# Eight transformer phases on two token groups: the order of steps on each engine from merged stage numbers to a written table

**Profiler page.** The page is one execution under the profiler, slowest core; times in us unless marked ns, Lnnn a source line. Parts: engine busy times, 40 slices in busy tenths (PEclk is TensorE's granted clock), DMA queues, the critical chain, the costliest instruction groups (busy, mean ns, idle before and its releaser), DMA issues.

```text
span 317.9 us, 4890 instructions; the slowest of 8 cores (309.9 to 317.9 us)
## 1 busy us (share of the span) xinstructions
PE 254.8 (80%) x1742; PEld 186.3 (59%) x1742; DVE 205.7 (65%) x654; ACT 113.9 (36%) x265; POOL 110.4 (35%) x163
## 2 busy tenths in 40 slices
PE   1774879999798997999988998898589977775473
PEld 1343548767566875578766876776357743553172
DVE  5693697445959479776878767583637572784254
ACT  1534225333435322452234322543135214640431
POOL 3662102646327255260615253620244142202200
PEclk9978599999979999999999999999858977895858
DMA  7980005980055000770021000000000000000000
GB/s 180 324 272 3 0 4 135 281 299 0 3 123 145 2 0 1 203 287 2 0 78 57 2 1 0 2 2 0 0 1 3 0 1 2 0 0 18 0 2 17
DMA packets 6088, 19.47 MB, mean 61 GB/s; under 512 B 1600, under 2 KB 2544, under 8 KB 5680
## 3 DMA queue, kind: packets, MB, share of 16 engines
q1 hardware_dynamic: 6064, 19.16, 20.5%
HBM read 18.81 MB, written 0.34 MB: 60 GB/s over the span
## 4 chain that ended last, share of the span: by engine, by line
PE 41%; DVE 25%; issue 19%; ACT 8%; POOL 6%; DMA 1%; POOLq 0%; DVEq 0%; ACTq 0%
PE ps L1560 6%; PE ps L1561 5%; PE ps L1575 5%; PE ps L1883 3%; DVE work L1663 3%; DVE work L1656 3%; PE ps L759 2%; PE ps L768 2%; PE ps L612 2%; DVE attn L878 2%; ACT attn L829 2%; POOL work L1646 1%; POOL expert_rstd L587 1%; DVE expert_yt L570 1%; ACT attn L834 1%
## 5 line engine op out<-in xcount | busy, mean ns | idle before, releaser
L1646 POOL TENSOR_TENSOR work<-work 128x256 f32<-128x256 f32 x64 | 46.0, 743 | 54.2 <-DMA work<-c_scratch 34.1
L1656 DVE SCALAR_TENSOR_TENSOR work<-work,ps 128x256 f32<-128x256 f32 x88 | 36.6, 415 | 38.9 <-ACT work L1617 38.5
L1617 ACT ACTIVATE work<-ps 128x256 f32<-128x256 f32 x88 | 33.5, 381 | 61.0 <-PE ps L1561 60.7
L1575 PE MATMUL ps<-work,raw 128*128 128x256 f32 x176 | 51.8, 389 | 2.8 <-POOL work L1646 2.4
L1560 PE MATMUL ps<-yT_expert,raw 128*128 128x256 f32 x144 | 46.7, 407 | 0.0
L1561 PE MATMUL ps<-yT_expert,raw 128*128 128x256 f32 x144 | 44.7, 393 | 0.0
L1663 DVE SCALAR_TENSOR_TENSOR work<-work,ps 128x256 f32<-128x256 f32 x88 | 36.8, 418 | 2.4
L1575 PEld LDWEIGHTS ps<-work,raw 128*128 128x128 f32 x176 | 30.8, 190 | 9.3 <-POOL work L1646 4.5
L1561 PEld LDWEIGHTS ps<-yT_expert,raw 128*128 128x128 f32 x144 | 28.7, 199 | 4.4
L1560 PEld LDWEIGHTS ps<-yT_expert,raw 128*128 128x128 f32 x144 | 25.6, 200 | 8.6 <-issue 5.8
L587 POOL TENSOR_TENSOR expert_rstd<-expert_rstd,minus_half 128x2 f32<-128x2 f32 x10 | 7.0, 705 | 60.6 <-DVE expert_rstd L566 60.0
(11 more groups left out here) (237 smaller groups left out, 464.5 us busy)
## 6 DMA issues: line engine op xcount, KB each, us to landing
work<-c_scratch SPq DMA_DIRECT2D x16, 256.0 KB, 7.1
raw<-in_experts SPq DMA_DIRECT2D x3, 1152.0 KB, 14.9
raw<-in_experts SPq DMA_DIRECT2D x4, 768.0 KB, 9.8
work<-c_scratch SPq DMA_DIRECT2D x4, 512.0 KB, 5.7
raw<-in_experts SPq DMA_DIRECT2D x2, 960.0 KB, 12.8
w_x<-in_w_x SPq DMA_DIRECT2D x1, 896.0 KB, 16.0
w_c<-in_w_c SPq DMA_DIRECT2D x1, 576.0 KB, 8.6
raw<-in_experts_up SPq DMA_DIRECT2D x1, 512.0 KB, 11.5
```

The source lines that it names most:

```text
L1575: nc.tensor.matmul(d_bank[:, 0:GC], weight(K, p, j, 2), V.prod[chunk_number(p, g, j) % PRODS], start=j == 0, stop=j == J - 1).then_inc(K.d ...
L1617: act.activation(V.th[n % 3], K.bank[up_bank(p, g, j)][:, 0:GC], ACT.Tanh, scale=0.5).then_inc(K.th_ready.sem, 1)
L1646: pool.tensor_tensor(prod, prod, V.c[:, r, :], ALU.mult).then_inc(K.hid_made.sem, 1)
L1656: dve.scalar_tensor_tensor(out=V.gate[n % 2], in0=V.th[n % 3], scalar=1.0, in1=bank[:, 0:GC], op0=ALU.add, op1=ALU.mult).then_inc(K.gate_m ...
```

**Starting point.**

| what | value |
|---|---|
| median of 3 runs | 319.04 us (315.63 to 319.71) |
| the profiled execution, its own time | 319.66 us |
| its span on the slowest core (core 1) | 317.9 us |
| spans of the 8 cores | 309.9 to 317.9 us |
| mean granted TensorE clock, core 1 / all cores | 0.906 / 0.906 to 0.936 |
| busy: TensorE (PE) | 254.8 us, 80% |
| busy: VectorE (DVE) | 205.7 us, 65% |
| busy: ScalarE (ACT) | 113.9 us, 36% |
| busy: GpSimd (POOL) | 110.4 us, 35% |
| chain that ended last, by engine | PE 41%, DVE 25%, issue 19%, ACT 8%, POOL 6% |
| DMA engines, mean busy share | 20.5% |

**Computes.**

```python
for layer in range(4):
    # A0, A1: 16 heads of 8; A2: 8 heads of 64; A3: 2 heads of 64 with a key mask
    x = x + tanh(g_xattn[layer]) * xattn[layer](layernorm(x), ctx_768)
    # F0: 32 experts (6 of them per token, in 4 of 8 expert groups) + shared
    # F1: 8 experts of 256 (2 per token) + shared; F2: 8 experts of 128 (2) + shared
    # F3: 4 experts of 256, with layer norms inside
    x = x + tanh(g_ffn[layer]) * experts[layer](layernorm(x))
```

**Patch.** Steps no longer yield numbers. Each engine has a written table of words: `name*n` runs the next n steps of the program `name`. `A0.1` is attention phase A0 of group 1; `front`, `up`, `down` are parts of an expert phase on TensorE, `gate` its tanh or its gate and product, `scale` GpSimd's part; `norm` is the layer norm at the head of a stage; `keysA2`, `keysA3` are the keys and values of the later attentions, made from the context inside phase F0 as before. The steps themselves hold the same computing instructions. Some steps get waits that make their order with respect to other programs explicit. A table's order need not be the one that the numbers gave: F0's first down step stands after the 4th up step in it, where the numbers put it after the 10th.

```diff
-START = {(A0, 0): 0, (A0, 1): 12, (A1, 0): 33, (A1, 1): 50, (A2, 0): 68.3, (A2, 1): 86.5, (A3, 0): 98, (A3, 1): 115.4,
-         (F0, 0): 10.5, (F0, 1): 27, (F1, 0): 45, (F1, 1): 62, (F2, 0): 79, (F2, 1): 97.2, (F3, 0): 113, (F3, 1): 128}
-LOOP = {(F0, 0): 13.2, (F0, 1): 30.3, (F1, 0): 47.6, (F1, 1): 65.8, (F2, 0): 86.3, (F2, 1): 103.4}
-CONTEXT, EARLY = 23, -11
+TENSOR_ORDER = """
+keysA0 A0.0 keysA0*2 A0.0*3 keysA1 A0.0*4 keysA1 frontF0.0*2 upF0.0 A0.1 upF0.0 A0.1 upF0.0 A0.1 upF0.0 A0.1 frontF0.0
+A0.1 downF0.0 upF0.0*3 A0.1 upF0.0*2 A0.1 downF0.0*2 upF0.0 A0.1 upF0.0 downF0.0 upF0.0 downF0.0*2 upF0.0 keysA2*6
+downF0.0 upF0.0*2 downF0.0 keysA2 upF0.0 frontF0.1 upF0.0 frontF0.1 keysA2 downF0.0*2 upF0.1*2 keysA3 downF0.0*7
+upF0.1 downF0.0 keysA3 frontF0.1 upF0.1 keysA3 upF0.1*2 A1.0 upF0.1 A1.0 upF0.1 A1.0*2 downF0.1 upF0.1*2 downF0.1 A1.0
+upF0.1 downF0.1 A1.0*2 upF0.1 downF0.1 A1.0 upF0.1 A1.0*2 downF0.1*3 A1.0 upF0.1 A1.0 upF0.1 downF0.1*2 upF0.1*2
+frontF1.0 downF0.1*2 frontF1.0 downF0.1 upF1.0*2 downF0.1*5 upF1.0 downF0.1 upF1.0 frontF1.0 upF1.0*2 A1.1 upF1.0 A1.1
+upF1.0 A1.1*2 downF1.0 upF1.0 downF1.0*2 upF1.0 downF1.0 A1.1 downF1.0*2 upF1.0 downF1.0 A1.1*2 upF1.0 A1.1 upF1.0
+A1.1*2 upF1.0 downF1.0 A1.1 upF1.0 A1.1 downF1.0 upF1.0 downF1.0*2 upF1.0*2 frontF1.1 downF1.0*2 frontF1.1 downF1.0
+upF1.1*2 downF1.0*4 upF1.1 downF1.0 upF1.1 frontF1.1 upF1.1 downF1.1 A2.0 upF1.1 A2.0*2 upF1.1 A2.0*2 upF1.1 downF1.1
+upF1.1 downF1.1 A2.0 upF1.1 downF1.1 A2.0*2 upF1.1 A2.0*2 upF1.1 A2.0*2 upF1.1 A2.0 downF1.1*2 upF1.1*3 frontF2.0
+upF1.1 frontF2.0 downF1.1*5 upF1.1 downF1.1*5 frontF2.0 downF1.1*2 frontF2.0 downF1.1 upF2.0 frontF2.0 upF2.0
+frontF2.0 downF2.0 A2.1 upF2.0 downF2.0 A2.1 frontF2.0 A2.1 upF2.0*2 A2.1*2 downF2.0*2 upF2.0 downF2.0 A2.1 upF2.0
+A2.1*2 downF2.0 upF2.0 A2.1*2 upF2.0 A2.1*2 downF2.0*2 A2.1 downF2.0*2 frontF2.1*2 A3.0*3 frontF2.1 upF2.1 frontF2.1*2
+A3.0 upF2.1 frontF2.1 A3.0*2 upF2.1 downF2.1 upF2.1 downF2.1 frontF2.1 A3.0 upF2.1 A3.0*2 upF2.1 A3.0*2 downF2.1
+A3.0*2 upF2.1 downF2.1 A3.0 upF2.1 F3.0 upF2.1 downF2.1*5 F3.0 downF2.1 F3.0 A3.1 F3.0 A3.1*2 F3.0*2 A3.1 F3.0*4
+A3.1*2 F3.0*4 A3.1 F3.0*2 A3.1*7 F3.1*15
+"""
+
+SCALAR_ORDER = """
+keysA0 gates*2 A0.0 keysA0 A0.0 keysA0 A0.0 keysA0 A0.0*3 keysA1*2 frontF0.0*2 A0.1 gateF0.0*2 A0.1*2 gateF0.0*2 A0.1
+gateF0.0*2 A0.1 gateF0.0*3 A0.1 gateF0.0 keysA2*3 gateF0.0 keysA2 gateF0.0*4 keysA2*3 frontF0.1 gateF0.0 frontF0.1
...
+
+VECTOR_ORDER = """
+padded context normA0.0*3 padded context normA0.0 padded selectors A0.0*4 rows normA0.1 A0.0*4 normF0.0*3 normA0.1
+normF0.0 normA0.1*2 frontF0.0*4 gateF0.0 frontF0.0*2 gateF0.0 frontF0.0 A0.1*2 frontF0.0 gateF0.0*2 frontF0.0
+gateF0.0*4 A0.1 gateF0.0*3 A0.1 gateF0.0*4 A0.1 gateF0.0*2 A0.1*2 gateF0.0*2 keysA3 A0.1 normF0.1 gateF0.0*3 normF0.1
+gateF0.0*3 normF0.1 gateF0.0*4 normF0.1 gateF0.0*3 frontF0.1*2 gateF0.0*2 frontF0.1*4 gateF0.1 frontF0.1 keysA3
+frontF0.1 keysA3 gateF0.0 gateF0.1 normA1.0 gateF0.1 normA1.0 gateF0.1 normA1.0 gateF0.1*2 normA1.0 gateF0.1*2
+frontF0.1 gateF0.1*7 A1.0*3 gateF0.1*3 A1.0 gateF0.1*2 A1.0 gateF0.1 A1.0 gateF0.1*3 A1.0 gateF0.1*2 A1.0 normF1.0*2
+gateF0.1 normF1.0 gateF0.1*2 normF1.0 gateF0.1*4 frontF1.0*2 gateF0.1 frontF1.0 gateF1.0*3 frontF1.0 gateF1.0 gateF0.1
+normA1.1*2 gateF1.0 normA1.1 gateF1.0*2 normA1.1 gateF1.0 frontF1.0 gateF1.0*6 A1.1*2 gateF1.0*2 A1.1*2 gateF1.0*2
+A1.1 gateF1.0*5 A1.1 gateF1.0 A1.1 gateF1.0*4 A1.1 normF1.1 gateF1.0 normF1.1*2 gateF1.0*3 normF1.1 gateF1.0*4
+frontF1.1*2 gateF1.1*3 frontF1.1*2 gateF1.1 gateF1.0 normA2.0*3 gateF1.1 frontF1.1 normA2.0 gateF1.1*8 A2.0*2 gateF1.1
+A2.0*2 prepare*2 gateF1.1*2 prepare gateF1.1*2 A2.0 prepare gateF1.1 A2.0 gateF1.1*2 A2.0 gateF1.1*4 A2.0 normF2.0*3
+gateF1.1*2 normF2.0 gateF1.1*4 frontF2.0 gateF1.1*2 frontF2.0 gateF1.1*3 frontF2.0 gateF1.1 normA2.1*3 gateF2.0*2
+normA2.1 gateF2.0*7 A2.1*3 gateF2.0 A2.1 gateF2.0*2 A2.1 gateF2.0*3 A2.1 gateF2.0*3 A2.1*2 normF2.1*3 gateF2.0
+normA3.0 normF2.1 normA3.0*3 frontF2.1*2 A3.0 frontF2.1 A3.0*3 gateF2.1*3 A3.0 gateF2.1 A3.0*4 gateF2.1 A3.0
+gateF2.1*5 A3.0*2 gateF2.1*2 A3.0 gateF2.1 A3.0 gateF2.1 normF3.0*2 gateF2.1 normF3.0 gateF2.1*3 F3.0 normF3.0*2
+gateF2.1 normA3.1*4 F3.0*4 A3.1*2 F3.0 A3.1*2 F3.0 A3.1 F3.0 A3.1*4 F3.0 A3.1 F3.0*2 A3.1 F3.0 A3.1 F3.0 A3.1*2
+normF3.1*5 F3.1*12
+"""
+
+POOL_ORDER = """
+constants*2 resets normA0.0 constants*2 spreadA0.0.0 spreadA0.0.1 spreadA0.1.0 constants normA0.0 spreadA0.1.1
+normF0.0 normA0.1 scaleF0.0*3 normA0.1 scaleF0.0*4 spreadA1.0.0 scaleF0.0*2 normF0.1 scaleF0.0*4 spreadA1.0.1
+scaleF0.0*3 keysA3 normA1.0 scaleF0.1 normA1.0 scaleF0.1*6 spreadA1.1.0 scaleF0.1 spreadA1.1.1 scaleF0.1*3 normF1.0
+scaleF0.1*5 normA1.1 scaleF1.0*3 normA1.1 scaleF1.0*6 normF1.1 scaleF1.0*7 normA2.0 scaleF1.1 normA2.0 scaleF1.1*9
+normF2.0 scaleF1.1*6 scaleF2.0 normA2.1 scaleF2.0*4 normA2.1 scaleF2.0*3 normF2.1 normA3.0*2 A3.0*2 scaleF2.1*8
+normF3.0*3 normA3.1 F3.0 normA3.1 F3.0 A3.1*2 F3.0 normF3.1*3 F3.1*3
+"""
-def in_turn(*programs):
-    at = [[next(program), i] for i, program in enumerate(programs)]
-    while at:
-        soonest = min(at)
-        try:
-            soonest[0] = next(programs[soonest[1]])
-        except StopIteration:
-            at.remove(soonest)
+def in_turn(order, programs):
+    for program in programs.values():
+        next(program)
+    for word in order.split():
+        name, _, times = word.partition("*")
+        for _ in range(int(times or 1)):
+            next(programs[name], None)
+    for name, program in programs.items():
+        assert next(program, "ended") == "ended", name

 # normed_vector: every yield loses its number
-    yield at + 0.2
+    yield
+    before = previous(p, g, ATTENTION if p in ATTENTION else EXPERT)
+    if before:
+        dve.wait_ge(L.y_ready.sem, L.y_ready.value(*before, 1))
+        dve.wait_ge(L.steps.sem, L.steps.ended(*before))
...
-    yield scaled
+    yield
+    if before:
+        dve.wait_ge(L.yT_psum.sem, L.yT_psum.value(*before, 1))

 # keys_spread_pool
+    else:
+        pool.wait_ge(K.fill, DIAG_FILLED)

 # experts_up_tensor, j == 0
+            pe.wait_ge(K.ln[p].yT_ready.sem, K.ln[p].yT_ready.value(p, g, 1))

 # experts_down_tensor, j == 0
+            if p != F2:
+                pe.wait_ge(K.cwT_ready.sem, K.cwT_ready.value(p, g, 1))

 # experts_front_scalar, F0
+        if g:
+            act.wait_ge(K.cw_psum.sem, K.cw_psum.value(p, 0, 1))

 # route_first
+    turned = previous(p, g, tuple(CHUNKS)) if p in CHUNKS else (F2, 1)
+    dve.wait_ge(K.cw_psum.sem, K.cw_psum.value(*turned, 1))
```

More of the change, by code:

```diff
@@ L906, in added @@
             residual(nc, dve, K, p, g, i, TG * g + i, K.bank[OT_SMALL[i]][:, P:2 * P])
-    yield at + 3.8
+    yield
     highest(0)
-    yield at + 4.4
+    yield
     shift(0)
-    yield at + 6.0
+    yield
     highest(1)
-    yield at + 6.6
+    yield
     shift(1)
-    yield at + 7.9
+    yield
     outputs(0)
-    yield at + (8.2 if p == A0 else 9.6)
+    yield
     added(0)
-    yield at + 10.1
+    yield
     outputs(1)
-    yield at + (10.4 if p == A0 else 11.6)
+    yield
     added(1)
@@ L1047, in l2_tensor @@
     weighted(0)
-    yield at + 7.0
+    yield
     turned(1)
-    yield at + 8.0
+    yield
     weighted(1)
-    yield at + 8.3
+    yield
     output_turned(0)
-    yield at + 9.1
+    yield
     project(0)
-    yield at + 9.3
+    yield
     output_turned(1)
-    yield at + 10.0
+    yield
     project(1)
@@ L1085, in l2_scalar @@
             .then_inc(K.q_ready.sem, 1)
-    yield at + 5.2
+    yield
     probs(0)
-    yield at + 6.1
+    yield
     probs(1)
-    yield at + 6.4
+    yield
     turned(0)
-    yield at + 7.4
+    yield
     turned(1)
-    yield at + 8.7
+    yield
     output_turned(0)
-    yield at + 9.6
+    yield
     output_turned(1)
@@ L1295, in l3_tensor @@
     weighted(0)
-    yield at + 9.9
+    yield
     turned(1)
-    yield at + 10.6
+    yield
     weighted(1)
-    yield at + 10.8
+    yield
     output_turned(0)
-    yield at + 11.3
+    yield
     project(0)
-    yield at + 11.4
+    yield
     output_turned(1)
-    yield at + 11.9
+    yield
     project(1)
@@ L1417, in l3_vector @@
     for i in range(TG):
-        yield at + 3.2 + 0.6 * i
+        yield
         square_means(i)
     for i in range(TG):
-        yield at + 5.0 + 0.6 * i
+        yield
         rms_normed(i)
     for i in range(TG):
-        for later in shift(i):
-            yield at + 7.5 + 0.9 * i + later
+        yield from shift(i)
     for i in range(TG):
-        yield at + 10.4 + 0.7 * i
+        yield
         outputs(i)
     for i in range(TG):
-        yield at + 11.6 + 0.6 * i
+        yield
         added(i)
@@ new lines, in pool_program @@
+    for p, g, stage in STAGES:
+        programs["norm" + stage] = normed_pool(nc, pool, K, p, g)
+        if p in (A0, A1):
+            for i in range(TG):
+                programs[f"spread{stage}.{i}"] = keys_spread_pool(nc, pool, K, p, g, i)
+        if p == A3:
```

(52 more changed lines are left out.)

419 lines of the change are left out of this document (192 added, 227 removed).

**Forecast.** The prediction took TensorE to bound the middle and a chain through all engines the two ends. Its sum was 319.0 - 6.6 - 1.5 + 1 = 311.9 us; it predicted 312 us, 303 to 320 in 8 of 10 cases.

**Effect.** Run time went down by 3.4%.

The changed kernel takes 307.01 us (median, 305.91 to 309.5), against 318.83 us before. The ratio is 0.966, with a 95% interval of 0.957 to 0.975: 11.8 us less. The profiled execution took 307.83 us, its slowest core (core 2) 306.1 us at a mean granted clock of 0.908. The other cores took 292.6 to 300.2 us. Some executions of every kernel fall into a slower state, with a lower granted clock on the cores of a die: the ratios leave such executions out, the medians include them.

A forecast was written before the change was run, and what follows sets the result against it.

The forecast's parts named there:

- The start and the last stage give nothing: Context load, first attention and F3 of group 1 stay chains in the same order; their 34.8 us of idle time stay.
- The middle gives idle time back: Between 40 and 280 us, shuffled steps at joints between stages take back 6.6 us of TensorE's waits.
- four waits of 9.9 us: At middle joints: late norm output 2.6 us, its late transposed copy 2.5, last down for X 2.4, down for GpSimd scale 2.4.
- The clock gives 1.5 us: Around 220 to 240 us, PE idle 5.7 us at granted clock 0.69; the reorder may give another 1.5 us of clock.
- The added waits cost 1 us: Waits added by the change ask for things long done and cost under 1 us in all; counted as 1 us.
- Held-back downs fill the fronts: Downs held back in bunches of 5 to 7 fill the next stage's front; part of the middle's 6.6 us.
- The way to the other side: A table puts steps ahead of their input, adding about 1 us at each of some four joints, no gain: 323 us.

**Why the prediction was right, and which of its terms were mis-sized.**

The forecast was 312 us, 7 us less than before, in a range of 303 to 320 us; 307.0 us were measured.

**The main cause.** TensorE is an in-order engine that was 80% busy, and its new order puts ready work between a step and the step that needs its result. On a core at the same clock (core 3, granted 0.930 and 0.932), over the five stages from F0 of group 1 to F2 of group 1, its idle time falls from 21.8 to 11.1 us and its busy time from 149.8 to 147.0 us; these 13.6 us are nearly all of the core's 14.5 us. On the eight cores the idle time of these stages was 20.6 to 21.8 us before and is 11.1 to 14.4 us after. That the order is the cause, and not the added waits, is shown by the kernel with all four tables in the old order, which took 320.1 us. That it is made stage by stage is shown by the kernel with only the later stages put back: F1 of group 1 took 38.0 us again instead of 33.3. That TensorE's table is needed is shown by the kernel with only its down steps put back: 317.6 us, a ratio of 0.996. It is not enough: with VectorE's norm and routing steps and all of GpSimd's steps back in the old order the kernel took 314.5 us. The four stages from F1 of group 0 to F2 of group 1 kept 10.0 of 11.0 us there, but F0 of group 1 took 41.6 us instead of 35.2. So the gain is one of the orders together.

**The start and the last stage give nothing: right on like cores.** On core 3 the first expert stage ended at 83.7 us before and at 84.3 us after, and the last stage, F3 of group 1 alone, takes 29.6 us in both. But the slowest core of the changed kernel, which sets the time, ended its first expert stage only at 89.9 us, where the slowest core before had done so at 85.0. Its granted clock was 0.81 in the first 40 us and 0.91 from there to 89.9 us, against 0.83 and 1.00 before. No run shows why.

**The middle gives idle time back: right in kind, too small.** The prediction took 6.6 us, two thirds of four waits of 9.9 us in all. On like cores the middle gave 13.6 us, 10.7 of them idle time. The four waits themselves gave less than was taken, 2.9 us on core 3: from F0 of group 1 on, the late norm output fell from 2.5 to 2.1 us, the down's wait for GpSimd from 2.4 to 2.0, the wait for X went from 2.4 to nothing, and the wait for the transposed norm output of an attention rose from 0.7 to 1.0. The other 7.8 us of idle time came from a dozen waits of 0.5 to 1.9 us each that the sum left out (the old order's wait of 1.9 us for the turned routing weights is 0.2 us after). And 2.8 us are busy time: the trace has 40 gaps of TensorE in these stages before and 22 after, and a matmul that ends a run counts as 0.38 us where one followed by another takes 0.22. Eighteen such tails come to 2.9 us, by an estimate from these rows. This is the step that failed: the largest four rows were taken for the whole of what an order can move. One of the four was also misread. It is not the last down of a phase that waited for X, but the transposes of the next phase's routing weights, which stood right behind the transposes of the output; they gave their 2.4 us because an up step was put between.

**The clock gives 1.5 us: not so on like cores, and open for the slowest.** On core 3 the granted clock in the stage of F2 of group 1 was 0.85 before and 0.84 after. Its idle time fell by 1.8 us (6.6 to 4.9), and the clock did not follow. The slowest core before had only 0.79 in this stage and was busy for 27.8 of 34.5 us; the slowest core after had 0.89 and was busy for 25.5 of 31.0 us. But before the change the eight cores lay between 0.79 and 0.94 there, and after it between 0.84 and 0.89, so it isn't shown that the order raised the clock.

**The added waits cost 1 us: borne out, as far as the noise lets it be seen.** The kernel with the old order and the added waits took 320.1 against 319.0 us, an interval of -0.2 to +2.2 us.

**Held-back downs fill the fronts: half right.** They are needed, for with the down steps put back the kernel took 317.6 us. But moved alone, with the rest in the old order, they gave 2 us (317.0 us), and the five stages from F0 of group 1 to F2 of group 1 were hardly shorter: 169.6 to 171.6 us over the cores, against 169.6 to 174.2 before. The other steps have to move with them.

**The way to the other side was real, and undersized.** The prediction priced a table that puts steps ahead of their input at 323 us. With TensorE's down and attention steps in the old order under the new tables of the other engines the kernel took 342.3 us, and TensorE stood for up to 2.5 us before attention steps whose input ScalarE had not made. And in the changed kernel itself one such place is left. F1 of group 0 takes 34.0 us on core 3, but 38.3 us on core 2, the slowest, and 38.1 and 37.4 us on cores 0 and 6; before, it took 36.5 to 37.0 us on all eight. In the new table the first down with a routing weight stands behind the 9th up step instead of the 11th. It waits for GpSimd, and GpSimd for the DMA that brings the weights back from DRAM. The chain of waits on core 3:

```profile
122.98 1.55 DMA c_scratch<-cw_rows
124.59 4.07 DMA work<-c_scratch
```

The same two transfers on core 2:

```profile
128.28 3.19 DMA c_scratch<-cw_rows
131.53 5.24 DMA work<-c_scratch
```

They take 2.8 us longer (on cores 0 and 6 2.7 and 1.9 us longer), and TensorE stands:

```profile
133.62 0.59 PE L1607 MATMUL ps<-work,raw 128*128 128x256 f32 x2
137.68 1.22 PE L1607 MATMUL ps<-work,raw 128*128 128x256 f32 x2 [3.47 <-POOL work L1679]
138.70 1.06 PE L1590 MATMUL ps<-yT_expert,raw 128*128 128x256 f32 x2
```

After the 3.47 us of standing, pairs of matmuls that took 0.59 us take 1.06 to 1.22 us, and the granted clock, 1.00 from 125 to 134 us, is 0.54 until 141.0 us, mostly the lower of its two levels:

```profile
137.60:141.00 3.40, 3.32 (x9) 2.67 (x10) 1.17 (x3) 0.35 (x1) 3.40 (x6) 0.54 1.01 424
```

Core 2 took 10.7 us longer than core 3 in this profile. This stage is 4.3 us of it; the larger part, 5.6 us, is that core 2 ended its first expert stage late, at the low clock. The up steps behind the waiting down did not pass it. The Trainium skill, in "PSUM — Partial Sum Buffer", section "Engine vs sequencer instructions", says that matmuls start and complete in program order; this trace agrees. The Trainium skill, in "DMA: Bandwidth & Descriptors", section "Latency and other measured facts", gives an HBM access as 0.2 us on average and 2 us at high load. The transfers above did differ by 1.6 and 1.2 us from core to core. On both cores the loads of the next expert weights are issued right behind the read back. No run here moves them away, so what made the transfers longer stays open.

**What stays open.** TensorE's new table with all of VectorE's, ScalarE's and GpSimd's old ones was not run. So it isn't shown how much of the middle's gain VectorE's and ScalarE's attention steps carry. Putting steps back by their count is also only one of many ways to do it; 1 or 2 us in the partial kernels may be due to where a step happened to land.

**What to carry to other kernels.**

Where an in-order engine is 80% busy and the rest of its time is many waits of half a microsecond, count all of its idle time as what an order can reach, not the largest rows: here 22 us were idle in the middle and half of them came back. Change the orders of all engines together. TensorE's down steps moved alone under the old orders gave 2 us, and TensorE's old order of downs and attention under the new orders of the others cost 23 us against the kernel before. When a step is pulled ahead whose input comes by DMA, leave room for the slowest core, which sets the time: transfers of 5.6 us on one core took 8.4 us on another. And read several cores before a stage's gain is believed: F1 of group 0 gave 1.5 to 3.0 us on five cores and cost 0.7 to 1.6 us on the other three.

**What the runs showed of the hardware that had not been expected.**

- The same two transfers through DRAM (8 KB of routing weights out, and the same weights spread over the partitions back) took 1.55 and 4.07 us on one core and 3.19 and 5.24 us on another, in the same execution. On a third core the read back took 6.76 us.
- Behind a stand of 3.47 us in a stream with granted clock 1.00 the pairs of matmuls went from 0.59 to between 1.06 and 1.22 us. The granted clock was 0.54 over the next 3.4 us, mostly the lower of the two levels (1.2 GHz), and 1.00 again behind them.
- Adjacent 128x256 float32 matmuls on different weights run at about 0.22 us each (10 in 2.16 us on core 2's chain) whether they are ups or downs (an up's pair starts 0.43 us after the pair before it). Bunching the downs therefore doesn't make them quicker; it only closes the gaps between them. The tail of each stand-alone group is counted as busy, which fits that busy time fell with the number of matmuls unchanged (1742).
